# Taking and sending a first attention unit's score maxima in two halves, with the instruction order planned anew

### What does this kernel compute?

```python
def _L0_attn_a_ref(x, w_att_val, wv_w, wv_b, out_w, out_b):
    x_h = x.reshape(b, t, h, d).transpose(0, 2, 1, 3)
    xw = jnp.einsum('bhtd,hde->bhte', x_h, w_att_val)
    att = jnp.einsum('bhte,bhse->bhts', xw, x_h) / jnp.sqrt(jnp.asarray(d, x.dtype))
    att = jax.nn.softmax(att, axis=-1)
    vx = x @ wv_w.T + wv_b
    ...
    return o @ out_w.T + out_b
...
    x = x + _L0_attn_a_ref(_layernorm(x, axis=-1), ...)
    x = x + _L0_ffn_ref(_layernorm(x, axis=-1), ...)
    x = x + _L0_attn_b_ref(_layernorm(x, axis=-1), ...)      # causal, then local attention
    x = x + _L0_ffn_ref(_layernorm(x, axis=-1), ...)
    x = x + _L1_attn_a_ref(_layernorm(x, axis=-1), ...)      # window, padded
    x = x + _L1_ffn_ref(_layernorm(x, axis=-1), ...)         # 8 experts, top 2
    x = x + _L1_attn_b_ref(_layernorm(x, axis=-1), ...)      # window and sinks
    x = x + _L1_ffn_ref(_layernorm(x, axis=-1), ...)
```

### Which lines change?

Only the first unit of the first batch's full attention is halved. Its 32 tiles of maxima are taken in the order of the query halves, 16 for queries 0 to 511 and then 16 for the rest; after each 16 the maxima are split, turned and sent, with four smaller DMAs for a half where the whole unit had two. The scores of a half of this unit wait for that half's maxima alone, the second part's sending also for the first's. The fillers may begin at 9 us of the plan in place of 60 us, may use banks that nobody has used yet, read `NOTHING` in place of `identb` (so they no longer wait for the constants `c1`), and ahead of a step planned before 90 us up to 150 of them may stand. All planner weights have new values, so the order of the instructions changes over the whole program. The matmul that turns the maxima still waits for `c1`.

```diff
-LEADS = dict(full=(2075, -1582, 2002, -3166), ffn1=(-5446, 2390, -1503, 3532), ...
+LEADS = dict(full=(2218, -898, 2043, -3176), ffn1=(-5780, 2990, -1188, 3794), ...
-URGENT = dict(back=-2970, ..., top_full=-1381, ..., tops_full=2185, tops_out_full=-1516, ...
+URGENT = dict(back=-3942, ..., top_full=-1254, ..., tops_full=2056, tops_out_full=-1894, ...
-SHORT = dict(pe=4316.0, act=969.0, dve=1357.0, pool=17578.0, sp=22529.0)
+SHORT = dict(pe=6399.0, act=973.0, dve=1357.0, pool=19195.0, sp=22899.0)
-WORTH = 93219.0
+WORTH = 282825.0
...
         if engine == "pe":
             since = self.free["pe"]
-            over = [b for b in range(8) if b in self.banks and self.banks[b].over(since)]
-            if over and since > 60000.0:
-                step.idle = int(max(now - since - (450.0 if self.mode == "quarters" else 200.0), 0.0) / 230.0), over[0], self.banks[over[0]].ends
+            over = [b for b in range(8) if (self.banks[b].over(since) if b in self.banks else b < 6)]
+            if over and since > 9000.0:
+                step.idle_at = since
+                step.idle = int(max(now - since - (450.0 if self.mode == "quarters" else 200.0), 0.0) / 230.0), over[0], self.banks[over[0]].ends if over[0] in self.banks else []
...
         def maxima(A, U):
-            ms, top = None, []
-            for hp in range(2):
-                for part in A.tops:
...
-            U["load"] = U["load"] + [s["dma"]]
+            halved = A.name == "full" and b == 0 and U["u"] == 0
+            ms, sent, loads = None, [], []
+            for half in range(2 if halved else 1):
+                top = []
+                for hp in range(2):
+                    for part in A.tops:
+                        if halved and part["tt"] // 4 != half:
+                            continue
...
+                own = half if halved else None
+                s = add("tops", [("dve", 900, "tops")], dict(top=top), dict(mt=MT), A=A, ms=ms, half=own)
+                if half == 1 or not halved:
+                    ms.give(s["tops"])
+                mt = s.use["mt"]
+                s = add("tops_turn", [("pe", 60, "tops_mm"), ("dve", 300, "tops_split")], dict(tops=[s["tops"]]), dict(bank=RA), mt=mt, half=own)
+                s.use["bank"].give(s["tops_split"])
+                s = add("tops_out", [("sp", 2 * ISSUE, "")], dict(tops=[s["tops_split"]], sent=sent), A=A, U=U, b=b, half=own,
+                        dmas=lambda s: [("q_in%s" % U["qo"].i, 2 if s["half"] is None else 4, 2200, 100)])
+                mt.give(s["dma"])
+                sent = [s["dma"]]
+                loads.append(U["load"] + sent)
+            U["loads"] = [loads[0], loads[-1]]
...
-                        s = add("scores", cost, dict(load=U["load"]), ...
+                        s = add("scores", cost, dict(load=U["loads"][half]), ...
...
             def nothing(bank, read, mode):
-                w.wait_ge("c1", C1)
                 w.wait_ge("nothing", 1)
                 w.wait_all(read)
-                to, moved = PS[:, bank, :], identb[:, :].unsqueeze(1).broadcast_to([128, 4, 128])
+                to, moved = PS[:, bank, :], NOTHING[:, :].unsqueeze(1).broadcast_to([128, 4, 128])
...
             def tops_turn(s):
...
                 w.wait_ge("c1", C1)
-                mm(RA[s.use["bank"].i][0:96, 0:128], MTb[:, :, :, :].rearrange("p i a r -> p (i a r)"), identb[:, :], start=True, stop=True).then_inc(S["tops_mm"], 1)
+                got = turned_tops(s["half"])
+                mm(RA[s.use["bank"].i][0:got.shape[1], 0:128], got, identb[:, :], start=True, stop=True).then_inc(S["tops_mm"], 1)
...
             for s in plan.order["pe"]:
                 n, bank, read = s.idle
-                for _ in range(min(n, 8)):
+                for _ in range(min(n, 8 if s.idle_at > 90000.0 else 150)):
                     nothing(bank, read, mode)
...
             def tops(s):
...
+                if s["half"] is not None:
+                    own = slice(4 * s["half"], 4 * s["half"] + 4)
+                    found = MS[:, :, :].rearrange("p (g t) j -> p g t j", t=8)[:, :, own, :]
+                    top, rest = [x[:, 0:16].rearrange("p (i r) -> p i r", i=4) for x in (MTa, MTc)]
+                    last(v.tensor_tensor(MTa[:, 0:16].rearrange("p (g t) -> p g t", t=4), found[:, :, :, 0], found[:, :, :, 1], ALU.max))
+                    settled()
...
             def tops_out(s):
                 w.wait_all(s.needs["tops"])
+                w.wait_all(s.needs["sent"])
                 for i in range(2):
...
-                    eng.dma_start(qo[row:row + 3, :, :], MTd[48 * i:48 * i + 48, :]).then_inc(got, 16)
+                    if s["half"] is None:
+                        eng.dma_start(qo[row:row + 3, :, :], MTd[48 * i:48 * i + 48, :]).then_inc(got, 16)
+                        continue
+                    for hp in range(2):
+                        at = 24 * i + 12 * hp
+                        eng.dma_start(qo[row:row + 3, hp, 512 * s["half"]:512 * s["half"] + 512], MTd[at:at + 12, :]).then_inc(got, 16)
```

More of the change, by code:

```diff
@@ L19 @@
 HOP = 200.0
-LEADS = dict(full=(2075, -1582, 2002, -3166), ffn1=(-5446, 2390, -1503, 3532), causal=(-1867, -5502, -261, -2126), local=(-2472, -1041, -3204, 2208), ffn2=(-2837, 8071, 3011, 541), padded=(-780, 543, 1134, -165), moe1=(4124, -3793, 2105, 1583), sink=(-14, 854, 434, 2880), moe2=(3151, -2635, -2559, -3240))
-URGENT = dict(back=-2970, biased=-4082, combine=267, consts=5641, dest=-5589, divide_causal=-3142, divide_full=-5035, divide_local=2609, divide_padded=-798, divide_sink=-10087, down=1655, experts_in=-627, gate_exp=-5036, gate_w=1021, k_padded=-2967, kv_global=57, latent=-2311, load_causal=-1024, load_full=-14382, load_local=3434, load_padded=3649, load_sink=-1054, mbd=-669, mixed=648, narrow=765, norm=4614, ones=-4606, out=38, padding=-1034, product_causal=112, product_full=2152, product_local=-2955, product_padded=-6058, product_sink=1490, project_causal=3496, project_full=-5876, project_local=-2580, project_padded=-1206, project_sink=4356, q_global=-3287, qk_rstd=-9612, qk_scaled=-6441, qk_squares=3159, qkv=2440, ranks=-4105, residual=1579, route=3440, rows_in=6522, rstd=8700, scaled=-1554, scaled_dirs=4821, scatter=1765, scores_causal=140, scores_full=-1440, scores_local=3231, scores_padded=-563, scores_sink=-607, sink_v=3194, slot_load=-202, slot_turn=-140, split_all=1788, split_hi=4797, split_lo=-2230, split_out_causal=2686, split_out_full=-1442, split_out_local=1006, split_out_padded=-6322, split_out_sink=1697, squares=-6443, stats=1382, store=1788, top_full=-1381, top_padded=335, top_sink=2060, tops_full=2185, tops_out_full=-1516, tops_out_padded=2191, tops_out_sink=-4787, tops_padded=7954, tops_sink=4781, tops_turn=3608, turn=3616, turn_add=2731, turn_mul=4936, up=-205, v_full=122, v_padded=-4368, weights=-1485, widen=1056, with_h=1170, zero=4406)
@@ L22 @@
-SHORT = dict(pe=4316.0, act=969.0, dve=1357.0, pool=17578.0, sp=22529.0)
+LEADS = dict(full=(2218, -898, 2043, -3176), ffn1=(-5780, 2990, -1188, 3794), causal=(-530, -5403, -99, -1989), local=(-2711, -1420, -2884, 1839), ffn2=(-3600, 6431, 4533, 59), padded=(-321, 440, 682, -236), moe1=(5090, -4052, 1236, 728), sink=(-681, -292, 1, 2160), moe2=(2699, -3734, -2136, -3607))
+URGENT = dict(back=-3942, biased=-3923, combine=-115, consts=5922, dest=-6401, divide_causal=-1877, divide_full=-4753, divide_local=3190, divide_padded=-934, divide_sink=-9930, down=1255, experts_in=-2066, gate_exp=-4918, gate_w=129, k_padded=-3190, kv_global=-1182, latent=-2169, load_causal=-1297, load_full=-14363, load_local=3044, load_padded=3979, load_sink=-1638, mbd=-83, mixed=548, narrow=1549, norm=2032, ones=-4081, out=327, padding=444, product_causal=-49, product_full=2609, product_local=-4237, product_padded=-6463, product_sink=1535, project_causal=3677, project_full=-6031, project_local=-2750, project_padded=-1085, project_sink=4146, q_global=-2943, qk_rstd=-10476, qk_scaled=-7052, qk_squares=2753, qkv=2329, ranks=-5227, residual=1318, route=1364, rows_in=7202, rstd=8860, scaled=-3291, scaled_dirs=4898, scatter=1440, scores_causal=780, scores_full=-1417, scores_local=3566, scores_padded=-689, scores_sink=-1059, sink_v=3913, slot_load=302, slot_turn=532, split_all=2015, split_hi=4216, split_lo=-3277, split_out_causal=2351, split_out_full=-1277, split_out_local=1608, split_out_padded=-7045, split_out_sink=1432, squares=-5733, stats=-42, store=131, top_full=-1254, top_padded=253, top_sink=2777, tops_full=2056, tops_out_full=-1894, tops_out_padded=3422, tops_out_sink=-4985, tops_padded=7887, tops_sink=4490, tops_turn=4749, turn=3671, turn_add=2735, turn_mul=6277, up=-1166, v_full=264, v_padded=-5122, weights=-1776, widen=2398, with_h=1021, zero=4771)
@@ L83, in __init__ @@
         self.kind, self.on, self.needs, self.given, self.dmas = kind, on, needs or {}, given, dmas
-        self.leaves, self.seen, self.idle = leaves or {}, False, (0, 0, ())
```

(43 more changed lines are left out.)

### Where does the old version spend its time?

How to read it: one execution, slowest core, us unless ns; L and a number is a source line. 1 busy time by engine, 2 the same in 40 slices (tenths; PEclk the granted TensorE clock), 3 DMA queues, 4 the chain that set the end, 5 groups by cost and what they waited for, 6 DMA issues and landing times.

```text
span 2371.7 us, 62644 instructions
## 1 busy us (share of the span) xinstructions
PE 2158.4 (91%) x26210; PEld 1221.7 (52%) x26210; DVE 1657.6 (70%) x3679; ACT 1426.3 (60%) x2105; POOL 669.4 (28%) x602
## 2 busy tenths in 40 slices
PE   5888998999999989999999999999899999989987
PEld 2222232233232423433565477656698787867986
DVE  8998888786778867521467264777676678776754
ACT  1367757868888687888677856445534424334332
POOL 3400000020020201322024344332354544523653
PEclk8999999999999999999999999999999999999999
DMA  6701200211122110311222165223375574734775
GB/s 171 238 18 25 52 17 18 59 34 25 23 66 59 46 24 24 91 45 42 48 82 78 44 196 160 52 79 91 86 210 177 172 206 140 218 103 117 221 231 178
DMA packets 160745, 235.23 MB, mean 99 GB/s; under 512 B 21968, under 2 KB 81872, under 8 KB 160208
## 3 DMA queue, kind: packets, MB, share of 16 engines
q1 hardware_dynamic: 145456, 206.81, 31.5%
q0 software_dynamic: 9984, 20.73, 2.5%
q10 hardware_dynamic: 5024, 3.67, 0.6%
HBM read 156.28 MB, written 73.88 MB: 97 GB/s over the span
## 4 chain that ended last, share of the span: by engine, by line
PE 60%; DVE 14%; ACT 11%; issue 6%; DMA 4%; POOL 3%; SPq 1%; DVEq 0%; POOLq 0%; ACTq 0%
PE PS L1182 14%; ACT PT L1344 9%; PE PS L1162 8%; PE PS L1231 7%; DVE MS L1586 6%; PE PS L1131 6%; PE PS L1248 4%; PE PS L1118 3%; PE PS L992 3%; PE PS L1031 2%; PE PS L1021 2%; PE PS L1192 2%; PE PS L1111 2%; DVE XN L1441 1%; PE PS L1042 1%
## 5 line engine op out<-in xcount | busy, mean ns | idle before, releaser
L1344 ACT ACTIVATE PT<-PS 128x1024 f32<-128x1024 f32 (+5 forms) x1200 | 1013.0, 906 | 366.4 <-PE PS L1162 352.4
L1586 DVE TENSOR_REDUCE MS<-PS 128x2 f32<-128x1024 f32 (+3 forms) x736 | 783.1, 1099 | 192.4 <-PE PS L1131 189.0
L1182 PE MATMUL PS<-PT,VA 128*9 128x512 f32 (+8 forms) x6720 | 560.9, 434 | 16.2 <-ACT PT L1344 15.5
L1162 PE MATMUL PS<-QO,KO 64*64 64x512 bf16 (+6 forms) x6240 | 422.4, 306 | 39.9 <-ACT PT L1344 30.7
L1162 PEld LDWEIGHTS PS<-QO,KO 64*64 64x64 bf16 (+2 forms) x6240 | 178.3, 106 | 285.4 <-ACT PT L1344 177.4
L1131 PE MATMUL PS<-KO,QO 61*64 61x512 bf16 (+2 forms) x3520 | 287.5, 328 | 36.0 <-DVE MS L1586 22.4
L1231 PE MATMUL PS<-SG,WB 128*128 128x128 f32 x2208 | 277.8, 278 | 6.8 <-DMA WB<-in_mW 5.3
L1231 PEld LDWEIGHTS PS<-SG,WB 128*128 128x128 f32 x2208 | 260.9, 193 | 14.9 <-DMA WB<-in_mW 7.1
L1131 PEld LDWEIGHTS PS<-KO,QO 61*64 61x64 bf16 (+1 forms) x3520 | 127.6, 105 | 237.5 <-DVE MS L1586 133.8
L1824 POOL DMA_INDIRECT scr_o<-SG,TO x184 | 180.8, 983 | 190.8 <-ACT SG L1379 160.0
L1182 PEld LDWEIGHTS PS<-PT,VA 128*9 128x9 f32 (+2 forms) x6720 | 125.9, 90 | 178.8 <-issue 106.5
(11 more groups left out here) (182 smaller groups left out, 2463.4 us busy)
## 6 DMA issues: line engine op xcount, KB each, us to landing
WB<-in_mW SPq DMA_DIRECT2D x184, 384.0 KB
PT<-scr_y SPq DMA_DIRECT2D x40, 264.0 KB, 4.9
PT<-scr_o SPq DMA_DIRECT2D x16, 512.0 KB, 5.3
QO<-scr_q_full SPq DMA_DIRECT2D x32, 192.0 KB
KO<-scr_k_full SPq DMA_DIRECT2D x32, 192.0 KB
QO<-scr_q_causal SPq DMA_DIRECT2D x32, 192.0 KB
QO<-scr_q_local SPq DMA_DIRECT2D x32, 192.0 KB
QO<-scr_q_padded SPq DMA_DIRECT2D x32, 192.0 KB
```

Of the source, the lines that this page charges most:

```text
L1162: p = mm(pb[c:c + n, h2, at:at + tn], k[:, k0 + c:k0 + c + n], q[:, t0:t0 + tn], start=not masked, stop=True, skip_group_check=masked)
L1182: p = mm(bank[32 * h:32 * h + D + 1, c0:c0 + tn], va[0:n, :], pt[0:n, plane, at:at + tn], start=s["first"] and j == 0, stop=s["last"] and ...
L1344: e = activation(pt[0:r, 0:n, a:b], ps[0:r, 0:n, a:b], ACT.Exp, scale=s["A"].scale)
L1586: v.tensor_reduce(to, got, AX.X, ALU.max).then_inc(S["top"], 1)
```

### What were the times without the change?

| | |
|---|---|
| device time, median of 3 runs | 2378.09 us (2375.72 to 2384.81) |
| the profiled execution: its time, its span | 2373.52 us, 2371.7 us |
| granted TensorE clock, mean over the span | 0.982 |
| TensorE matmul busy | 2158.4 us (91%) |
| VectorE busy | 1657.6 us (70%) |
| ScalarE busy | 1426.3 us (60%) |
| GpSimd busy | 669.4 us (28%) |
| chain that ended last, by engine | PE 60%, DVE 14%, ACT 11%, issue 6%, DMA 4%, POOL 3% |

### What was predicted before the run?

VectorE's maxima were taken as the limit up to 90 us, TensorE, 91% busy, as nearest its limit overall. 2378 minus 10 (earlier exponentials), minus 2 (clock), nearly nothing for added operations: 2366 us, range 2344 to 2388.

### Faster or slower?

Run time stayed within half a per cent, up by 0.28%.

The changed kernel takes 2384.84 us (median of 42 runs, 2375.29 to 2397.5) against 2377.41 us (median of 42, 2366.84 to 2388.55) for the kernel before: a ratio of 1.0028, 95% interval 1.0019 to 1.0037. It is slower by 0.28%; 2366 us was forecast. (The ratios here are worked out over all runs of both kernels; the quotient of the medians, here 1.0031, can differ in the last places.) In the changed kernel L1145 and L1601 are the matmuls and reductions of the maxima, L1177, L1359 and L1197 the scores, exponentials and products, L998 the fillers and L1610 to L1625 the splitting of the maxima.

The account below looks back on a forecast made before the run.

Parts of the forecast that it names:

- its two credits: The forecast's two deductions from 2378 us: 10 us for earlier exponentials in the first unit, 2 us for the early clock.
- the small VectorE operations added by the second splitting of maxima: First unit's maxima: halving adds about 2 us of small VectorE operations, counted as nearly nothing in the sum.
- two DMA issues more: Sending of the first unit's maxima: the change adds two DMA issues, with no time of their own in the sum.
- the limit of the first 90 us: Start of the program: VectorE limits, reducing maxima almost without a gap, 39 tiles at 1.22 us in 54 us.
- The gain of about 10 us that was expected: First unit: ScalarE starts near 71 us, moving about 14 us of TensorE work earlier; about 10 us reach the end.
- The prediction's own way to the other side: Later half and next prologues served worse, fillers delay work, ScalarE waits for maxima: about 2392 us; slower by over 0.5%: 0.15.
- The reason given for the missing part: 110 to 300 us: VectorE 89% busy, ScalarE 71%, so maxima hold back part of the 14 us there.
- The clock term: 40 to 50 us: fillers from the start lift the 0.50 clock, worth 1 to 2 us.
- The new order: Whole program: the changed instruction order may add or take an estimated 10 us both ways.

### Why was the prediction wrong?

2366 us was forecast and 2384.84 us measured, 19 us more: inside the stated range of 2344 to 2388 us, but slower than the kernel before where faster was forecast. About 7 us of this is a collision that the prediction did not have; the other 12 us are its two credits, 10 us for the earlier exponentials and 2 us for the clock, of which none shows in the time even once the collision is gone.

**The main cause of the slower time.** The prediction took the small VectorE operations added by the second splitting of maxima as about 2 us, and as nearly nothing in its sum. In the changed kernel the first part's splitting took 9.2 us, because it now comes at 61 us and not at 80 us, just when GpSimd runs a query split and four bias additions: the four small operations took 2.12, 2.26, 2.26 and 2.26 us in place of 0.18 to 0.19. With GpSimd's bias additions held back until the splitting is done, and all else and every engine's order as in the changed kernel, the splitting took 2.9 us and the program 0.9998 (0.9987 to 1.0009) of the kernel before, against 1.0028. A second pair that differs in that wait alone, both without the early fillers, measured 2385.59 and 2378.42 us. So the term that was mis-sized is the splitting: the two of the changed kernel take 9.2 and 1.9 us where one took 1.1, which is 10 us more and not 2, and holding back the additions removed the loss. The hint was in the trace of before, where a small operation on 8 partitions met the first of the bias additions:

```profile
61.62 9.24 POOL L1797 TENSOR_TENSOR X<-X,c_rest 128x1024 f32<-128x1024 f32 x4
61.64 2.40 DVE L1727 TENSOR_SCALAR HOT<-c_rest 8x128 f32<-8x128 f32 x1
```

The prediction did not read it. It also counted two DMA issues more; the four smaller transfers of a half make eight where there were two. The four of the first half took 3.1 us to issue, but all were issued more than 8 us before the first exponential.

**Why 6 to 7 us of it reach the end.** The prediction had VectorE as the limit of the first 90 us, and up to the first exponential that was right: the reductions follow each other almost without a gap. A stop of VectorE there shifts all that follows. At the first, the 33rd, the 128th and the 400th exponential the trace of the kernel with the additions held back is 7.2 us ahead of that of the changed one each time, of which 0.7 us is an earlier first reduction.

**The gain of about 10 us that was expected.** Sixteen reductions fewer ahead of the exponentials were to let them start at 71 us, 19.5 us sooner than at 90.5. The mechanism came, in part: the first exponential starts 7.5 us sooner, and 14.7 us sooner (75.8 us) once the additions are held back. But even then the program takes what the kernel before takes (0.9998), and at most 0.13% less by its interval. The prediction let 10 of 14 us of TensorE work moved forward count at the end. Where the head start went shows first in the timeline of that kernel, about 134 us:

```profile
130.55 1.57 SPq L1917 DMA_DIRECT2D QO<-MTd  x2
...
134.81 1.02 ACT L1359 ACTIVATE PT<-PS 128x1024 f32<-128x1024 f32 x1 [7.68 <-PE PS L1177]
```

ScalarE is through with the first unit at 125.3 us, then, after one other operation, waits 7.7 us before this exponential, since the second unit's maxima are split, turned and sent (issued at 130.55 us) only after their last reduction at 128.4 us. In the kernel before the first unit's exponentials lasted until 139.8 us and hid that sending; the second unit began at 141.7 us with almost no pause. So of 14.6 us at the first exponential 6.9 are left at the 33rd. By the 128th the kernel is 5.3 us behind (276.5 against 271.2 us): 16 exponentials take 24.4 us in the third unit's first half where they took 20.7, and 19.1 to 19.6 us after that where they took 16.2 to 16.5. By the 400th the two are level again (649.0 and 648.7 us).

A count of both kinds of work says what was traded. By 188 us the kernel before has ended 114 reductions of maxima and 60 of these exponentials, the kernel with the additions held back 109 and 65. By 277 us the counts are 171 and 130 against 171 and 128, and by 650 us 380 and 400 in both. Exponentials were put ahead of reductions; their total was the same by 188 us already. This part is read from two traces; no run isolates it, and none has the new weights without the halving, so what the new order adds or takes by itself stays open. The prediction's own way to the other side, that what ScalarE gains is spent waiting for maxima, describes the pause before the second unit.

**The reason given for the missing part.** The prediction said that from 110 to 300 us the maxima on VectorE, 89% busy, hold part of the gain back. Where it was tested, from 88 to 128 us, this was wrong for the work on VectorE: with the second unit's 32 reductions cut from 1.22 to 0.69 us each, VectorE waited 16.1 of 40 us before them, and neither the second unit's exponentials (134.64 us against 134.81) nor the end moved (1.0001 of before, 0.9987 to 1.0016). In that stretch the reductions' waits end with a tile from TensorE, ScalarE's with scores from TensorE, and TensorE's mostly with an exponential; the fixed order of the three paces it. Which link is the tightest was not isolated, and after 128 us nothing was tested: there, up to 300 us, 8.5 of the 22.3 us that TensorE waits before scores, maxima and products end with a reduction.

**The clock term.** 1 to 2 us were credited to fillers from the start. They did lift the clock from 0.50 to 1.00 between 40 and 50 us. But without them the changed kernel took 1.0030 of before, with them 1.0028, and with the additions held back 1.0000 and 0.9998, each known to a tenth of a per cent: no gain to be measured, as VectorE is busy through that window at either clock. No cost is to be measured either. The 2.9 us by which the first reduction comes later than before are there without them too, when a normalisation and a copy on VectorE come just ahead of it, and also with the old planner weights and the fillers (39.3 us); what they come from was not isolated.

**The new order.** It was given 10 us both ways. With the old weights on the halved kernel the time was 1.0052 of before, and 1.0039 with the additions held back: on the halved kernel the choice of the order matters by a few tenths of a per cent, within that allowance. The collision accounts for the loss without it.

### What carries over to other kernels?

When small VectorE operations are moved to another time, look at what GpSimd does at that time, and price each of them by the GpSimd operation it may have to wait out, not by its own 0.2 us. An earlier start is worth only what the next thing that this engine waits for comes earlier: look for the wait that the old schedule hid. And a high busy share names no limit: make the operation cheaper in the same order, and an unchanged time says that it was not one there.

### What did the runs show of the hardware?

A VectorE operation of 0.17 us beside a GpSimd operation of 2.1 to 2.3 us took 2.1 to 2.3 us and ended within 0.1 us after it; then the next one met the next, four times in a row. GpSimd is not slowed: its four bias additions took 9.23 us beside the splitting and 9.25 us mostly beside reductions. Reductions from PSUM are not held: one took 1.22 us at 62.88 us and stayed so as the additions began. The Trainium skill says as much in "SBUF — State Buffer", section "Who interferes with whom": VectorE and GpSimd share a pair of SBUF ports as an exclusive lock, which a cast, a tensor-scalar operation or one with two SBUF inputs may need and a reduction on trn2 does not. The rows above agree, for operations of as few as 16 elements a partition.

The granted clock stayed at 1.00 in 10 to 60 us with the early fillers, and fell to 0.59 in 40 to 50 us without them, in the same order of real work.
